# The state update of a gated recurrence: affine copy on ScalarE and product on GpSimd replaced by one more VectorE instruction

## The chip, the cores and the metric

The kernel runs on one core of a Trainium2 chip. The metric is the device time of one execution in microseconds. The kernel before took 2195.31 us, the median of 3 runs (2191.51 to 2196.2).

## The reference

Thirty-two samples `x` of 512 nodes by 128 features pass through four graph layers over one 512 x 512 adjacency matrix. Each layer adds its output to its input and normalises the rows. Layers 0 to 2 are a masked attention, a gated edge aggregation and a Chebyshev filter. Layer 3 is the one that the change touches, a gated recurrence of five steps:

```python
def step(h, _):
    m_in = jnp.einsum('nm,bmd->bnd', in_matrix, h)
    m_out = jnp.einsum('nm,bmd->bnd', out_matrix, h)
    av = jnp.concatenate([m_in, m_out], axis=-1)
    u3 = h @ u3_w.T + u3_b
    z = jax.nn.sigmoid(av @ w3_w.T + w3_b + u3)
    r = jax.nn.sigmoid(av @ w4_w.T + w4_b + u3)
    hv = jnp.tanh(av @ w5_w.T + w5_b + (r * h @ u5_w.T + u5_b))
    h = (1.0 - z) * h + z * hv
    return (h, None)
```

Everything is float32.

## The kernel before

Work is done in eight rounds of four samples. Each of the four slots s = 0 to 3 holds one sample with its own buffers, so that samples in different stages fill the engines together. Every engine runs its own list of stages in a fixed order. The table `SCHEDULE` gives each stage a length and, for ScalarE, VectorE and GpSimd, a lag behind TensorE. `body(engine)` lays the four slots beside each other, 7.30 us apart in a pair and 14.28 us between pairs, sorts by time and so writes out the order of each engine's instructions. The order is static: an instruction that waits on a semaphore holds up all that stands behind it on its engine. Each engine loops over the rounds with its own branch. Slots run over from one round into the next.

A step k (0 to 4) of the recurrence for one slot is kept transposed, features on partitions, 128 x 512 float32 per tile. Its instructions are these.

- TensorE multiplies the two halves of the state with the adjacency matrix (L1063, L1064, eight instructions). ScalarE casts the result (`gT_hi`, L552) and VectorE takes the remainder (`gT_lo`, L665).
- TensorE forms the r gate (L890 to L892), ScalarE takes its tanh (L556), and VectorE computes `rh` = (r + 1) * H (L839).
- TensorE forms the z gate (L1085 to L1087). In stage `v` ScalarE takes its tanh into `z_gate` (L560), then the affine copy `kept` = 0.5 - 0.5 * z_gate (L562). GpSimd multiplies `kept` by H (L425). With `z_gate` a tanh of half the argument, z is (z_gate + 1) / 2 and `kept` is (1 - z), then (1 - z) * H.
- TensorE adds the product with `rh` (L1093, two instructions). In stage `rh` ScalarE takes the tanh of the candidate into `h_new` (L566), VectorE forms (z_gate + 1) * h_new (L844), and then H = 0.5 * h_new + kept (L848).
- Stage `split`: ScalarE casts H into `xT_hi` (L570), and in stage `m` of the next step GpSimd takes the remainder `xT_lo` = H - xT_hi (L420).
- Stage `t`: TensorE transposes H in four pieces (L885 with operand H); ScalarE casts `nh_hi` (L575), VectorE takes `nh_lo` (L665); both feed L1063 and L1064 of the next step. After the last step VectorE adds the transposed state to X (L859) instead.

GpSimd also does the small square-root work of the normalisations (L388, L390), on which VectorE's L696 waits, and larger sums in layers 0 and 1 (L381, L383, L399, L407). `z_gate`, `h_new` and `rh` are parts of E[s], `kept` is a part of S[s], and H[s] a tile of its own, all in SBUF.

Of the kernel before, what the change touches and what calls it, by code (L numbers as in the profile page):

```python
# [25 lines left out]
ALU = mybir.AluOpType  # L26
ACT = mybir.ActivationFunctionType
# [3 lines left out]
SLOTS = 4  # L31
PAIRS = SLOTS // 2
STEPS = 5
# [107 lines left out]
def run(engine, stages, r, first=False, last=False):  # L141

    for name, s, behind in body(engine):
        if name in stages and not (first and behind) and not (last and not behind):
            stages[name](s, r - behind)
# [11 lines left out]
    + [f"{name}{k}" for k in range(STEPS) for name in ("m", "r", "z", "hv")])}  # L157
VECTOR = {name: n + 1 for n, name in enumerate(
    ["rsum", "elu_low1", "elu1", "src_bias", "self", "elu_low2", "elu2"]
    + [f"{name}{k}" for k in range(STEPS) for name in ("rh", "update", "h")])}  # L160
POOL = {name: n + 1 for n, name in enumerate(
    ["half_sum0", "edge_sum0", "std0", "rstd0", "bias1", "half_sum1", "edge_sum1", "sum_lo", "std1", "rstd1", "bias2",
     "std2", "rstd2"] + [f"{name}{k}" for k in range(STEPS) for name in ("h_lo", "kept")] + ["std3", "rstd3"])}
TURNS, XTS, GTS, NHS, PRODUCTS, VECTORS, POOLS = map(len, (TURNED, XT, GT, NH, PRODUCT, VECTOR, POOL))
NORMS = 4

# [1 line left out]
def build(nc, x, adj, q, k, v, Wi, bi, We, be, Wn, bn, Wm, bm, cheb_w, cheb_b,  # L168
# [7 lines left out]
    with ExitStack() as ctx:  # L176
# [3 lines left out]
        def sem(name):  # L180
            return ctx.enter_context(nc.semaphore(name))

        def sems(name, n=SLOTS):
            return [sem(f"{name}{i}") for i in range(n)]
# [34 lines left out]
        def per_slot(name, shape, dt=F32):  # L219
            return [sb(f"{name}{s}", shape, dt) for s in range(SLOTS)]  # L220
# [10 lines left out]
        S = per_slot("S", [P, 2, N])  # L231
        U = per_slot("U", [P, N])
        H = per_slot("H", [P, N])
# [31 lines left out]
        z_gate = [E[s][:, 1, :] for s in range(SLOTS)]  # L265
        h_new = [E[s][:, 2, :] for s in range(SLOTS)]
        rh = [E[s][:, 3, :] for s in range(SLOTS)]
        kept = [S[s][:, 1, :] for s in range(SLOTS)]


        s_adj, s_qk, s_gru, s_cheb, s_small = sem("s_adj"), sem("s_qk"), sem("s_gru"), sem("s_cheb"), sem("s_small")
# [18 lines left out]
        cheb_kept = sems("cheb_kept")  # L290
        lap_hi_ready = sems("lap_hi_ready", PAIRS)
        r_done, z_done, hv_done = sems("r_done"), sems("z_done"), sems("hv_done")
        keep_done = sems("keep_done")

        xT_lo_ready, gT_lo_ready, nh_lo_ready = sems("xT_lo_ready"), sems("gT_lo_ready"), sems("nh_lo_ready")
        cheb_lo_ready = sems("cheb_lo_ready")
# [4 lines left out]
        vector_done = sems("vector_done")  # L301
# [5 lines left out]
        pool_done = sems("pool_done")  # L307
# [49 lines left out]
        def _(pool):  # L357
# [57 lines left out]
            def stage_m(s, r, k):  # L415

                pool.wait_ge(xT_hi_ready[s], XT_HIS * r + XT_HI["x3" if k == 0 else f"h{k - 1}"])
                if k == 0:
                    pool.wait_ge(copied[s], 3 * r + 3)
                nc.gpsimd.tensor_tensor(xT_lo[s][:, :], H[s][:, :], xT_hi[s][:, :].bitcast(F32), ALU.subtract).then_inc(pool_done[s], 1)  # L420

            def stage_v(s, r, k):

                pool.wait_ge(keep_done[s], STEPS * r + k + 1)
                nc.gpsimd.tensor_tensor(kept[s], kept[s], H[s][:, :], ALU.mult).then_inc(pool_done[s], 1)  # L425

            stages = {"scores23": stage_scores23, "x1": stage_x1, "turn_xh": stage_turn_xh, "sums1": stage_sums1,
                      "cheb23": stage_cheb23}
            for n in range(NORMS):
                stages[f"spread{n}"] = lambda s, r, n=n: norm(s, r, n)  # L430
            for k in range(STEPS):
                stages[f"m{k}"] = lambda s, r, k=k: stage_m(s, r, k)
                stages[f"v{k}"] = lambda s, r, k=k: stage_v(s, r, k)
            run("gpsimd", stages, 0, first=True)
            with pool.Fori(1, ROUNDS) as r:
                run("gpsimd", stages, r)
# [3 lines left out]
        def _(act):  # L440
# [117 lines left out]
            def stage_v(s, r, k):  # L558
                act.wait_ge(product[s], PRODUCTS * r + PRODUCT[f"z{k}"])
                nc.scalar.activation(z_gate[s], psB[s][:, :], ACT.Tanh, scale=0.5, bias=z_bias[:, :]).then_inc(z_done[s], 1)  # L560
                act.wait_ge(z_done[s], STEPS * r + k + 1)
                nc.scalar.activation(kept[s], z_gate[s], ACT.Copy, scale=-0.5, bias=0.5).then_inc(keep_done[s], 1)  # L562

            def stage_rh(s, r, k):
                act.wait_ge(product[s], PRODUCTS * r + PRODUCT[f"hv{k}"])
# [6 lines left out]
            def stage_t(s, r, k):  # L572
# [4 lines left out]
            stages = {"x0": stage_x0, "query": stage_query, "scores01": stage_scores01, "scores23": stage_scores23,  # L577
                      "mix": stage_mix, "x1": stage_x1, "xh": stage_xh, "turn_xh": stage_turn_xh, "agg": stage_agg,
                      "sums1": stage_sums1, "self": stage_self, "x2": stage_x2, "cheb01": stage_cheb01, "cheb23": stage_cheb23,
                      "lap1": stage_lap1, "x3": stage_x3}  # L580
            for k in range(STEPS):
                stages[f"m{k}"] = lambda s, r, k=k: stage_m(s, r, k)
                stages[f"r{k}"] = lambda s, r, k=k: stage_r(s, r, k)
                stages[f"v{k}"] = lambda s, r, k=k: stage_v(s, r, k)
                stages[f"rh{k}"] = lambda s, r, k=k: stage_rh(s, r, k)
                if k < STEPS - 1:
                    stages[f"split{k}"] = lambda s, r, k=k: stage_split(s, r, k)
                    stages[f"t{k}"] = lambda s, r, k=k: stage_t(s, r, k)
# [6 lines left out]
        def _(dve):  # L595
# [245 lines left out]

            def stage_rh(s, r, k):
                dve.wait_ge(hv_done[s], STEPS * r + k + 1)
                nc.vector.scalar_tensor_tensor(out=h_new[s], in0=z_gate[s], scalar=1.0, in1=h_new[s],  # L844
                                               op0=ALU.add, op1=ALU.mult).then_inc(vector_done[s], 1)
                dve.wait_ge(vector_done[s], VECTORS * r + VECTOR[f"update{k}"])
                dve.wait_ge(pool_done[s], POOLS * r + POOL[f"kept{k}"])
                nc.vector.scalar_tensor_tensor(out=H[s][:, :], in0=h_new[s], scalar=0.5, in1=kept[s],  # L848
                                               op0=ALU.mult, op1=ALU.add).then_inc(vector_done[s], 1)

            def stage_t(s, r, k):
# [5 lines left out]
            def stage_last(s, r):  # L857
# [4 lines left out]
            stages = {"x0": stage_x0, "query": stage_query, "scores01": stage_scores01, "scores23": stage_scores23,  # L862
                      "sums0": stage_sums0, "x1": stage_x1, "xh": stage_xh, "gates": stage_gates, "turn_xh": stage_turn_xh,
                      "agg": stage_agg, "sums1": stage_sums1, "self": stage_self, "out1": stage_out1, "x2": stage_x2, "cheb01": stage_cheb01,
                      "cheb23": stage_cheb23, "lap1": stage_lap1, "lap_lo": stage_lap_lo, "lap2": stage_lap2, "x3": stage_x3, "last": stage_last}
# [3 lines left out]
            for k in range(STEPS):  # L869
                stages[f"m{k}"] = lambda s, r, k=k: stage_m(s, r, k)  # L870
                stages[f"r{k}"] = lambda s, r, k=k: stage_r(s, r, k)
                stages[f"rh{k}"] = lambda s, r, k=k: stage_rh(s, r, k)
                if k < STEPS - 1:
                    stages[f"t{k}"] = lambda s, r, k=k: stage_t(s, r, k)
# [273 lines left out]
```

## Time and profile before

| | |
|---|---|
| median of 3 runs | 2195.31 us (2191.51 to 2196.2) |
| span of the profiled execution | 2194.4 us |
| TensorE busy (matmuls) | 1938.3 us, 88% of the span |
| VectorE busy | 1709.0 us, 78% |
| ScalarE busy | 1182.5 us, 54% |
| GpSimd busy | 1027.3 us, 47% |
| mean granted TensorE clock | 0.952 of full speed |

The profiled execution is known by its span, from the first to the last instruction on the core; it lies within the runs' spread and 0.9 us under their median. Busy time of an engine is the time in which at least one of its instructions ran. Matmuls are pipelined, so TensorE's busy time counts overlapped ends. A duration on VectorE or GpSimd includes the time for which the instruction was held after its start. One round takes about 267 us; the round read here in detail runs from 1360 to 1630 us, with the loop's branch on VectorE at its end.

### The profile page before, as it was taken

How to read it: one execution, taken by the hardware profiler on the slowest of the kernel's cores; microseconds unless marked ns; L12 is line 12 of the kernel's file. 1: busy time of each engine (PE TensorE's matmuls, PEld its weight loads, DVE VectorE, ACT ScalarE, POOL GpSimd, SP SyncE). 2: the span in 40 equal slices, each digit the busy share in tenths (PEclk: the TensorE clock that was granted, in tenths of full speed). 3: DMA queues.
4: the chain of work that ended last, by engine and by line, in shares of the span. 5: the costliest groups of instructions: out<-in, count | busy, mean ns of one | idle time of the engine just before them, and what ended most of it. 6: DMA issues, size and time to landing. Idle time of an engine off the chain costs nothing.

```text
span 2194.4 us, 26908 instructions
## 1 busy us (share of the span) xinstructions
PE 1938.3 (88%) x8891; PEld 1418.6 (65%) x8891; DVE 1709.0 (78%) x3821; ACT 1182.5 (54%) x2177; POOL 1027.3 (47%) x812
## 2 busy tenths in 40 slices
PE   3998989899897998879988899888998889888897
PEld 2576765777556775567755777557765577656675
DVE  6977688866798668986689866997679876698767
ACT  1545665366553665436654466544765446554464
POOL 2634456344463444624456344553455535455344
PEclk6999999999999999989999899999999999999998
DMA  2000010000100001000010000100000000000000
GB/s 64 1 1 1 1 39 0 1 1 1 40 0 1 1 1 40 0 1 0 1 40 1 1 1 1 39 1 1 1 14 27 1 1 1 21 20 1 1 1 20
DMA packets 13512, 21.29 MB, mean 10 GB/s; under 512 B 2720, under 2 KB 5024, under 8 KB 13216
## 3 DMA queue, kind: packets, MB, share of 16 engines
q1 hardware_dynamic: 10768, 18.68, 2.6%
q8 instruction: 86, 1.41, 0.3%
q10 hardware_dynamic: 2576, 0.53, 0.1%
q14 instruction: 82, 0.67, 0.1%
HBM read 10.82 MB, written 8.39 MB: 9 GB/s over the span
## 4 chain that ended last, share of the span: by engine, by line
PE 47%; DVE 29%; POOL 7%; ACT 7%; issue 6%; DMA 2%; SPq 0%; POOLq 0%; DVEq 0%; ACTq 0%
DVE X L696 5%; PE psA L1063 5%; PE psA L1064 5%; PE psB L890 4%; PE psB L892 3%; PE psB L891 3%; PE psA L885 3%; DVE H L848 3%; PE psA L1093 3%; DVE E L752 3%; DVE stat L675 3%; DVE E L844 2%; PE psA L890 2%; POOL rstd L390 2%; PE psA L891 2%
## 5 line engine op out<-in xcount | busy, mean ns | idle before, releaser
L425 POOL TENSOR_TENSOR S<-S,H 128x512 f32<-128x512 f32 x160 | 215.8, 1349 | 489.1 <-ACT S L562 489.1
L1063 PE MATMUL psA<-adjT_hi,nh_hi 128*128 128x512 f32 x640 | 273.7, 428 | 0.0
L1064 PE MATMUL psA<-adjT_hi,nh_lo 128*128 128x512 f32 x640 | 260.5, 407 | 0.0
L420 POOL TENSOR_TENSOR xT_lo<-H,xT_hi 128x512 fp32r<-128x512 f32 x160 | 240.4, 1510 | 32.8 <-ACT xT_hi L570 22.0
L381 POOL TENSOR_TENSOR S<-E 128x1024 f32<-128x1024 f32 x64 | 152.8, 2388 | 172.3 <-DVE E L710 119.1
L696 DVE TENSOR_SCALAR X<-X,mv,rstd 128x128 f32<-128x128 f32 x512 | 214.6, 482 | 16.2 <-POOL rstd L390 16.2
L388 POOL TENSOR_TENSOR rstd<-mv,eps_cols 128x4 f32<-128x4 f32 x128 | 49.3, 385 | 378.0 <-DVE mv L689 378.0
L844 DVE SCALAR_TENSOR_TENSOR E<-E 128x512 f32<-128x512 f32 x160 | 148.9, 931 | 95.3 <-ACT E L566 94.7
L665 DVE TENSOR_TENSOR nh_lo<-psA,nh_hi 128x512 fp32r<-128x512 f32 x128 | 88.0, 687 | 137.1 <-ACT nh_hi L575 137.1
L848 DVE SCALAR_TENSOR_TENSOR H<-E,S 128x512 f32<-128x512 f32 x160 | 165.2, 1032 | 9.3
L1093 PE MATMUL psA<-E,u5T 128*128 128x512 f32 x320 | 165.6, 599 | 0.0
L665 DVE TENSOR_TENSOR gT_lo<-psA,gT_hi 128x512 fp32r<-128x512 f32 x192 | 131.1, 683 | 43.3 <-ACT gT_hi L552 32.2
L560 ACT ACTIVATE E<-psB,z_bias 128x512 f32<-128x512 f32 x160 | 110.1, 688 | 83.1 <-PE psB L1087 69.7
L390 POOL TENSOR_TENSOR rstd<-rstd,neg_half 128x4 f32<-128x4 f32 x128 | 148.3, 1158 | 10.0
L1063 PEld LDWEIGHTS psA<-adjT_hi,nh_hi 128*128 128x128 f32 x640 | 125.9, 197 | 34.3 <-issue 3.8
L556 ACT ACTIVATE E<-psB,r_bias 128x512 f32<-128x512 f32 x160 | 110.4, 690 | 68.2 <-PE psB L892 65.8
L1064 PEld LDWEIGHTS psA<-adjT_hi,nh_lo 128*128 128x128 f32 x640 | 125.7, 196 | 31.2 <-issue 3.8
L552 ACT CAST gT_hi<-psA 128x512 fp32r<-128x512 f32 x160 | 93.8, 586 | 84.8 <-PE psA L1064 84.8
L839 DVE SCALAR_TENSOR_TENSOR E<-E,H 128x512 f32<-128x512 f32 x160 | 109.7, 686 | 33.1 <-ACT E L556 31.3
L570 ACT CAST xT_hi<-H 128x512 fp32r<-128x512 f32 x128 | 78.9, 617 | 85.7 <-DVE H L848 85.7
L984 PE MATMUL psA<-E,U 128*128 128x512 f32 x256 | 116.6, 598 | 9.5 <-DVE E L752 9.2
L885 PE MATMUL psA<-ident,X 128*128 128x128 f32 x384 | 72.3, 320 | 59.5 <-DVE X L696 59.5
(224 smaller groups left out, 5473.3 us busy)
## 6 DMA issues: line engine op xcount, KB each, us to landing
xin<-in_x SPq DMA_DIRECT2D x32, 256.0 KB, 2.7
out<-X SPq DMA_DIRECT2D x32, 256.0 KB, 2.0
E<-in_adj SPq DMA_DIRECT2D x1, 1024.0 KB, 6.0
E<-in_L_gnn_w_w SPq DMA_DIRECT2D x3, 128.0 KB, 7.0
E<-in_L_gnn_weight SPq DMA_DIRECT2D x1, 192.0 KB, 6.0
E<-in_L_gnn_u_w SPq DMA_DIRECT2D x2, 64.0 KB, 6.6
Wm_sb<-in_L_gnn_Wm ACTq DMA_DIRECT2D x1, 128.0 KB, 6.4
E<-in_L_gnn_q SPq DMA_DIRECT2D x1, 64.0 KB, 5.7
```

The lines of the kernel that those rows point to most:

```text
L381: nc.gpsimd.tensor_tensor(S[s][:, :, :], E[s][:, 0:2, :], E[s][:, 2:4, :], ALU.add).then_inc(pool_done[s], 1)
L390: nc.gpsimd.tensor_tensor(rstd[s][:, :], rstd[s][:, :], neg_half[:, :], ALU.pow).then_inc(pool_done[s], 1)
L420: nc.gpsimd.tensor_tensor(xT_lo[s][:, :], H[s][:, :], xT_hi[s][:, :].bitcast(F32), ALU.subtract).then_inc(pool_done[s], 1)
L425: nc.gpsimd.tensor_tensor(kept[s], kept[s], H[s][:, :], ALU.mult).then_inc(pool_done[s], 1)
L665: return nc.vector.tensor_tensor(lo, src, hi.bitcast(F32), ALU.subtract)
L696: last = nc.vector.tensor_scalar(X[s][:, t, :], X[s][:, t, :], mv[s][:, 0, t:t + 1], rstd[s][:, t:t + 1], ALU.subtract, ALU.mult)
L844: nc.vector.scalar_tensor_tensor(out=h_new[s], in0=z_gate[s], scalar=1.0, in1=h_new[s], op0=ALU.add, op1=ALU.mult).then_inc(vector_done[s], 1)
L848: nc.vector.scalar_tensor_tensor(out=H[s][:, :], in0=h_new[s], scalar=0.5, in1=kept[s], op0=ALU.mult, op1=ALU.add).then_inc(vector_done[s], 1)
L885: last = nc.tensor.transpose(dst[:, t * P:(t + 1) * P], src(t), ident[:, :])
L1063: nc.tensor.matmul(psA[s][:, :], hi, adjT_hi[:, m, :], start=(m == 0), stop=False)
L1064: last = nc.tensor.matmul(psA[s][:, :], lo, adjT_hi[:, m, :], start=False, stop=(exact and m == TILES - 1))
L1093: nc.tensor.matmul(psA[s][:, :], U5[:, :], rh[s], start=False, stop=True).then_inc(product[s], 1)
```

## The change

L562 and L425 go, with the semaphore between them and the stage `v` on GpSimd. VectorE computes h_new - H in place, then (z_gate + 1) times that, then H = 0.5 * that + H. The schedule table, and with it the order of all stages, stays as it was. The counts that number VectorE's and GpSimd's instructions are adapted (`VECTOR` gains `diff`, `POOL` loses `kept`).

```diff
@@ scalar, stage_v
                 nc.scalar.activation(z_gate[s], psB[s][:, :], ACT.Tanh, scale=0.5, bias=z_bias[:, :]).then_inc(z_done[s], 1)
-                act.wait_ge(z_done[s], STEPS * r + k + 1)
-                nc.scalar.activation(kept[s], z_gate[s], ACT.Copy, scale=-0.5, bias=0.5).then_inc(keep_done[s], 1)
@@ gpsimd
-            def stage_v(s, r, k):
-
-                pool.wait_ge(keep_done[s], STEPS * r + k + 1)
-                nc.gpsimd.tensor_tensor(kept[s], kept[s], H[s][:, :], ALU.mult).then_inc(pool_done[s], 1)
@@ vector, stage_rh
                 dve.wait_ge(hv_done[s], STEPS * r + k + 1)
+                nc.vector.tensor_tensor(h_new[s], h_new[s], H[s][:, :], ALU.subtract).then_inc(vector_done[s], 1)
+                dve.wait_ge(vector_done[s], VECTORS * r + VECTOR[f"diff{k}"])
+                dve.wait_ge(z_done[s], STEPS * r + k + 1)
                 nc.vector.scalar_tensor_tensor(out=h_new[s], in0=z_gate[s], scalar=1.0, in1=h_new[s],
                                                op0=ALU.add, op1=ALU.mult).then_inc(vector_done[s], 1)
                 dve.wait_ge(vector_done[s], VECTORS * r + VECTOR[f"update{k}"])
-                dve.wait_ge(pool_done[s], POOLS * r + POOL[f"kept{k}"])
-                nc.vector.scalar_tensor_tensor(out=H[s][:, :], in0=h_new[s], scalar=0.5, in1=kept[s],
+                nc.vector.scalar_tensor_tensor(out=H[s][:, :], in0=h_new[s], scalar=0.5, in1=H[s][:, :],
                                                op0=ALU.mult, op1=ALU.add).then_inc(vector_done[s], 1)
```

## Rows read from the trace of the kernel before

**Rows 1.** The page: busy time of the engines, and the chain by engine and line.
```profile
PE 1938.3 (88%) x8891; PEld 1418.6 (65%) x8891; DVE 1709.0 (78%) x3821; ACT 1182.5 (54%) x2177; POOL 1027.3 (47%) x812
...
PE 47%; DVE 29%; POOL 7%; ACT 7%; issue 6%; DMA 2%; SPq 0%; POOLq 0%; DVEq 0%; ACTq 0%
DVE X L696 5%; PE psA L1063 5%; PE psA L1064 5%; PE psB L890 4%; PE psB L892 3%; PE psB L891 3%; PE psA L885 3%; DVE H L848 3%; PE psA L1093 3%; DVE E L752 3%; DVE stat L675 3%; DVE E L844 2%; PE psA L890 2%; POOL rstd L390 2%; PE psA L891 2%
```
**Rows 2.** Busy time of VectorE, ScalarE, TensorE and GpSimd in two stretches (us).
```profile
1360.00:1395.00 35.00, 27.96 (x114) 17.92 (x112) 30.82 (x83) 19.19 (x33) 17.07 (x15) 1.00 0.16 48
...
1527.00:1630.00 103.00, 101.94 (x436) 75.34 (x435) 65.85 (x83) 69.23 (x117) 46.95 (x33) 1.00 0.00 1
```
**Rows 3.** Groups by line and shape, whole span: busy us, mean ns | idle before.
```profile
L848 DVE SCALAR_TENSOR_TENSOR H<-E,S 128x512 f32<-128x512 f32 x160 | 165.2, 1032 | 9.3
L844 DVE SCALAR_TENSOR_TENSOR E<-E 128x512 f32<-128x512 f32 x160 | 148.9, 931 | 95.3 <-ACT E L566 94.7
...
L562 ACT ACTIVATE S<-E 128x512 f32<-128x512 f32 x160 | 101.0, 631 | 5.1
...
L420 POOL TENSOR_TENSOR xT_lo<-H,xT_hi 128x512 fp32r<-128x512 f32 x160 | 240.4, 1510 | 32.8 <-ACT xT_hi L570 22.0 <-ACT H L548 10.7
L425 POOL TENSOR_TENSOR S<-S,H 128x512 f32<-128x512 f32 x160 | 215.8, 1349 | 489.1 <-ACT S L562 489.1
```
**Rows 4.** Waits: total us, times, longest; the last from 1530 to 1630 us.
```profile
POOL xT_lo L420 <- ACT xT_hi L570: 22.0, 8, 2.7
...
ACT E L566 <- PE psA L1093: 13.0, 49, 1.0
...
PEld psA L885 <- DVE H L848: 3.5, 5, 1.1
```
**Rows 5.** Timeline, GpSimd and VectorE, step 0 of slot 1: start, duration (us).
```profile
1537.24 1.30 POOL L425 TENSOR_TENSOR S<-S,H 128x512 f32<-128x512 f32 x1 [3.35 <-ACT S L562]
1538.50 1.74 POOL L420 TENSOR_TENSOR xT_lo<-H,xT_hi 128x512 fp32r<-128x512 f32 x1
...
1539.12 1.66 DVE L848 SCALAR_TENSOR_TENSOR H<-E,S 128x512 f32<-128x512 f32 x1
```
**Rows 6.** Timeline around step 2 of slot 1, on all four engines.
```profile
1585.60 0.61 ACT L570 CAST xT_hi<-H 128x512 fp32r<-128x512 f32 x1
...
1585.74 0.98 DVE L844 SCALAR_TENSOR_TENSOR E<-E 128x512 f32<-128x512 f32 x1 [2.27 <-ACT E L566]
1586.76 0.69 DVE L848 SCALAR_TENSOR_TENSOR H<-E,S 128x512 f32<-128x512 f32 x1
...
1590.24 1.74 POOL L420 TENSOR_TENSOR xT_lo<-H,xT_hi 128x512 fp32r<-128x512 f32 x1
...
1588.22 0.60 PE L885 MATMUL psA<-ident,H 128*128 128x128 f32 x4
...
1595.98 0.66 PE L885 MATMUL psA<-ident,H 128*128 128x128 f32 x4 [0.66 <-DVE H L848]
```
**Rows 7.** Timeline around step 3 of slot 1, on ScalarE, VectorE and TensorE.
```profile
1611.70 0.62 ACT L570 CAST xT_hi<-H 128x512 fp32r<-128x512 f32 x1 [0.50 <-DVE H L848]
1612.23 0.68 ACT L566 ACTIVATE E<-psA,hv_bias 128x512 f32<-128x512 f32 x1
...
1612.94 0.69 DVE L844 SCALAR_TENSOR_TENSOR E<-E 128x512 f32<-128x512 f32 x1 [1.27 <-ACT E L566]
1613.66 0.69 DVE L848 SCALAR_TENSOR_TENSOR H<-E,S 128x512 f32<-128x512 f32 x1
...
1614.60 0.60 PE L885 MATMUL psA<-ident,H 128*128 128x128 f32 x4
```
**Rows 8.** Timeline, VectorE and TensorE, where TensorE ends its round (step 4).
```profile
1636.09 0.69 DVE L839 SCALAR_TENSOR_TENSOR E<-E,H 128x512 f32<-128x512 f32 x1
1637.07 1.12 DVE L696 TENSOR_SCALAR X<-X,mv,rstd 128x128 f32<-128x128 f32 x4 [0.30 <-POOL rstd L390]
...
1640.99 0.49 PE L890 MATMUL psB<-gT_hi,Gw_hi 128*128 128x512 f32 x1 [2.34 <-issue]
```

More of the change, by code:

```diff
@@ L159 @@
     ["rsum", "elu_low1", "elu1", "src_bias", "self", "elu_low2", "elu2"]
-    + [f"{name}{k}" for k in range(STEPS) for name in ("rh", "update", "h")])}
+    + [f"{name}{k}" for k in range(STEPS) for name in ("rh", "diff", "update", "h")])}
 POOL = {name: n + 1 for n, name in enumerate(
     ["half_sum0", "edge_sum0", "std0", "rstd0", "bias1", "half_sum1", "edge_sum1", "sum_lo", "std1", "rstd1", "bias2",
-     "std2", "rstd2"] + [f"{name}{k}" for k in range(STEPS) for name in ("h_lo", "kept")] + ["std3", "rstd3"])}
+     "std2", "rstd2"] + [f"h_lo{k}" for k in range(STEPS)] + ["std3", "rstd3"])}
 TURNS, XTS, GTS, NHS, PRODUCTS, VECTORS, POOLS = map(len, (TURNED, XT, GT, NH, PRODUCT, VECTOR, POOL))
@@ L267, in build @@
         rh = [E[s][:, 3, :] for s in range(SLOTS)]
-        kept = [S[s][:, 1, :] for s in range(SLOTS)]
         s_adj, s_qk, s_gru, s_cheb, s_small = sem("s_adj"), sem("s_qk"), sem("s_gru"), sem("s_cheb"), sem("s_small")
@@ L292, in build @@
         r_done, z_done, hv_done = sems("r_done"), sems("z_done"), sems("hv_done")
-        keep_done = sems("keep_done")
         xT_lo_ready, gT_lo_ready, nh_lo_ready = sems("xT_lo_ready"), sems("gT_lo_ready"), sems("nh_lo_ready")
@@ L432, in _ @@
                 stages[f"m{k}"] = lambda s, r, k=k: stage_m(s, r, k)
-                stages[f"v{k}"] = lambda s, r, k=k: stage_v(s, r, k)
             run("gpsimd", stages, 0, first=True)
```

## The prediction, made before the changed kernel ran

> **What bounds the kernel now.** I read the page first: no engine is full over the span, TensorE comes nearest with 88%, VectorE follows with 78%, and the chain that ended last lies on TensorE for 47% and on VectorE for 29% [rows 1]. So the bound changes by stage. The busy time by stretch says where. In the recurrence, 1527 to 1630 us of the round read here, TensorE is busy for 101.94 of 103 us and VectorE for 65.85; in the 35 us in which the last steps overlap the next samples' first layer, VectorE is busy for 30.82 and TensorE for 27.96 [rows 2]. Sixteen of a round's twenty state updates lie in the first kind of stretch, four in or beside the second.
>
> Then the groups that the change touches [rows 3]. L844 and L848 take 0.93 and 1.03 us on average, though an undisturbed one takes 0.69 [rows 6, 7]. The timeline shows the rest as a hold by GpSimd. L848 starts at 1539.12 while L420 runs; L420 ends at 1540.24, L848 at 1540.78, 0.54 later [rows 5]. The reverse holds too: L420 started at 1538.50 beside L844 and took 1.74 us, where L425 in front of it, undisturbed, took 1.30. Whoever comes second waits for the other's whole instruction. The Trainium skill, "SBUF — State Buffer", section on SBUF's two separate sides, calls this pair of ports an exclusive lock and not a shared bandwidth; by a mere sharing a late overlap would cost tenths and the collisions counted below would cost about a third as much. By that rule, the trace agrees.
>
> The chain passes through L848 for 3% and L844 for 2% of the span [rows 1], 66 and 44 us, or some 64 and 47 of 160 instances at their means. The moment at which H is ready matters in about 4 cases of 10.
>
> **What goes.** L562, 160 x 0.631 = 101 us of ScalarE, and L425, 160 x 1.349 = 216 us of GpSimd [rows 3]. Neither engine is the bound, so what counts is what stood behind them. L566 waited for its product only 49 times in 160 [rows 4]; in most others it followed L562, and comes up to 0.63 earlier. L420 waited for its xT_hi in a step after the first only 8 times [rows 4]; otherwise it had been queued, mostly behind L425. In [rows 5] it starts as L425 ends, and so runs into L848. Without L425 it runs at once when xT_hi is there.
>
> **What comes.** 160 subtractions of two SBUF tiles. No row shows this very form; the nearest is L839, which also reads E and H and writes E, 0.69 us [rows 8]. It cannot be below nothing; with a GpSimd instruction in the way it takes up to 1.66, as L848 does [rows 5]. I take 0.69, and 0.72 on the path, the distance of the two dependent starts 1612.94 and 1613.66 [rows 7]. The chain candidate tanh to H was two instructions, 0.72 + 0.69 = 1.41 undisturbed and 0.93 + 1.03 = 1.96 on average; it becomes three, 0.72 + 0.72 + 0.69 = 2.13 undisturbed. The waits on z_done and on the subtraction's own count cost nothing more: L560 stands ahead of L566 on ScalarE, so z is older than the candidate; were that order gone, up to one 0.69 tanh would be added. Behind the subtraction on VectorE stand nh_lo, gT_lo and L839 of other slots, which TensorE waits for; where VectorE has gaps they hide it, 37 of 103 us in the recurrence.
>
> Undisturbed, then, H would come 0.17 later than the mean of now, less the earlier L566: about even. What decides is which triples meet an L420. Place by place, per round:
>
> Step 0. In [rows 5] L844 and L848 were both held. The new triple starts after L420 is through: 0.97 of hold and up to 0.63 of ScalarE go, 0.72 comes, so H is some 0.9 earlier. But TensorE can only regain what it waits for H: 3.5 us in five weight-load waits of the whole recurrence [rows 4], of which a part is the ordinary gap between two loads; I reckon with 2. I book 0.4 of it here, as the waits seen in [rows 6] take most of it later: **-0.4**.
>
> Step 2, slot 1. L844 starts at 1585.74 and H is ready at 1587.45; TensorE transposes it at 1588.22 [rows 6], 0.77 of slack. The cast L570 of slot 0 ends at 1586.21. Its L420 ran only at 1590.24; unqueued it asks at 1586.3, gets the ports when the subtraction ends at 1586.43, and holds them for 1.30 to 1587.73. The middle instruction then ends 0.54 later, at 1588.27, and H at 1588.99: 1.5 later, 0.8 beyond the slack. The next slots repeat the pattern (each L420 now comes 0.07 after the cast of the slot before, in the midst of the triple), where before they met one, too; the last of them had TensorE waiting 0.66 [rows 6]. Between -0.7, if the L420s slip through, and +1.5. I take **+1.0**, nearer to the upper end because the gap between the triples there, about 0.6, is less than the 1.3 of an L420.
>
> Step 3. The cast of slot 0 (L570) stands ahead of slot 1's tanh (L566). It ends at 1612.32, so L420 would run 1612.39 to 1613.69, exactly where the subtraction wants to start, 1612.94 [rows 7]. It ends at 1614.23, H at 1615.67 instead of 1614.35, and TensorE wanted it at 1614.60. Slot 0's H is some 0.2 earlier (its L844 waited for L425), so +1.1 at the upper end; -0.9 would be all that is left of TensorE's waits. I take **+0.8**.
>
> Step 1 I book at nothing: its slots lie further apart, so H comes 0.7 later without a collision and the slack of [rows 6], 0.77, covers it; if that slack is gone there, each slot adds up to 0.7, which belongs to rival (c).
>
> The end of the round. VectorE comes to L839 at 1636.09 with no wait in front of it; TensorE's L1093 waits for L839, its loop branch for L1093, and it restarts 2.34 later [rows 8]. The whole added 0.7 passes to TensorE there, and 0.4 more two slots on, where VectorE's wait of 0.30 for L390 [rows 8] hides part of a 0.7. Against it, L425 no longer holds VectorE's short instructions in that stretch, about 0.4. **+0.7**, between +0.2 and +1.1.
>
> Sum: -0.4 + 1.0 + 0.8 + 0.7 = +2.1 per round, x 8 = +17 us. The span becomes 2194.4 + 17 = 2211; the median of the runs lies 0.9 above the span, which makes 2212.
>
> **The rivals.** (a) Faster. The L420s, no longer behind L425, finish before the triples or fall into gaps; ScalarE's 101 us and the early tanh come through. TensorE then regains the 2.0 us per round, the end of the round costs 0.4: -1.6 x 8 = -13, 2182. It decides if the subtraction starts 1.3 us or more after the cast of the slot before has ended. For it: 0.58 us of holding per pair of L844 and L848 on average [rows 3]. Against it: the distances in [rows 6, 7].
>
> (b) Even, the two cancelling: 2195.
>
> (c) Every added instruction is paid. Where H is on the chain it costs 0.72 and nothing comes earlier: 64 x 0.72 = +46, 2241. For it: twenty dependent instructions per round more. Against it: the holds by L425 surely go. The Trainium skill, "VectorE: DVE Perf Modes", rules for kernel authors, says to keep the count of VectorE instructions down, since each pays for its own pipeline drain; it speaks against the change and would make it this case. The trace has the rule's price, 0.72 between dependent starts, but it is paid only on the path.
>
> (d) VectorE becomes the bound throughout: 160 x 0.69 = 110 us more, 2305. It has 22% idle, so hardly.
>
> (e) The change does nothing (the removed work was all covered, the new too): 2195, hardly to be told from (b).
>
> **How the numbers follow.** A measurement of this kernel can tell about 0.2%, 4.4 us. The forecast has 0.50, with 2200 to 2226 of its own (the ends of its terms give +3.4 x 8 = +27 at most); (a) 0.22, (b) and (e) 0.15, (c) 0.11, (d) 0.02. Faster by over 0.2% has 0.22, within 0.2% has 0.15 and a hundredth of the forecast's low end, 0.16, slower 0.62. The range goes from 2183, which takes in nearly half of (a), to 2232, towards (c).
>
> **What would show it.** Right: VectorE's busy time up by 60 to 110 us; L848 near 0.7 on average, the middle instruction well above 0.8, held by L420 and by nothing else; L420 starting 0.07 after the cast and waiting for L570 in most of its 160 instances; TensorE's waits for H (L885) longer than 3.5 us in the recurrence; rounds about 2 us longer. Wrong: the subtraction and the other two near 0.69 throughout, TensorE's waits for H shorter, the end of the round unmoved; then it is (a). A longer TensorE wait without any hold on VectorE would be (c).

## The result, and the profile after

| | before | after |
|---|---|---|
| median on the same chip | 2193.41 us (4 runs, 2190.44 to 2196.2) | 2206.76 us (4 runs, 2205.09 to 2211.16) |
| ratio after / before | | 1.0062 [1.0044, 1.008] |
| profiled execution: its time, its span | 2196.2 us, 2194.4 us | 2211.16 us, 2209.4 us |
| mean granted TensorE clock | 0.952 | 0.953 |

The changed kernel is slower by 0.6%. The forecast was 2212 us; the median is 5 us under it. Against these four runs of before (one more than stood ahead of the prediction) the change adds 13 us, where the forecast had 17. A round, between two of TensorE's loop branches, took 268.2 us on average over six rounds before and takes 270.2 now: 2.0 us more, eight times.

The edit moves the lines of the code. L834 is now the subtraction, L837 the product with z_gate + 1, L840 the last instruction that writes H; L829 is `rh` (L839 before), L418 `xT_lo` (L420), L560 `xT_hi` (L570), L556 the candidate's tanh (L566), L877 the transposes (L885), L1085 the product with `rh` (L1093), L882 the r gate (L890), L686 the normalisation (L696).

The page of after: busy time, and the chain by engine and by line [rows 1].

```profile
PE 1939.3 (88%) x8891; PEld 1421.2 (64%) x8891; DVE 1757.7 (80%) x3981; ACT 1092.7 (49%) x2017; POOL 793.0 (36%) x652
PE 48%; DVE 35%; issue 6%; ACT 5%; POOL 4%; DMA 2%; SPq 0%; POOLq 0%; DVEq 0%; ACTq 0%
DVE X L686 6%; PE psA L1055 5%; PE psA L1056 5%; PE psA L1085 4%; PE psB L882 4%; PE psB L884 4%; PE psB L883 3%; DVE E L834 3%; DVE E L837 3%; PE psA L877 3%; DVE stat L665 3%; DVE E L742 3%; PE psA L882 2%; DVE H L840 2%; PE psA L884 2%
```

GpSimd lost 234 us of work and ScalarE 90, VectorE gained 48.7. The chain moved with it: VectorE's share went from 29% to 35%, GpSimd's from 7% to 4%, ScalarE's from 7% to 5%. Work was taken from engines that were not the limit and put on one that is next to it.

The groups of after that answer to [rows 3]: busy us, mean ns, idle time before.

```profile
L834 DVE TENSOR_TENSOR E<-E,H 128x512 f32<-128x512 f32 x160 | 133.2, 832 | 87.7 <-ACT E L556 87.0
...
L837 DVE SCALAR_TENSOR_TENSOR E<-E 128x512 f32<-128x512 f32 x160 | 126.4, 790 | 5.5
...
L840 DVE SCALAR_TENSOR_TENSOR H<-E,H 128x512 f32<-128x512 f32 x160 | 110.7, 692 | 5.4
```

```profile
L418 POOL TENSOR_TENSOR xT_lo<-H,xT_hi 128x512 fp32r<-128x512 f32 x160 | 215.0, 1346 | 649.4 <-ACT xT_hi L560 633.8 <-ACT H L540 15.3
```

The last instruction is now never held (0.692 us). The first is held by 0.14 on average and the second by 0.10, though these three are the same size as L829 at 0.686. The pair of before took 314 us in sum, the triple takes 370. The remainder L418 has become shorter (1.510 before, 1.346 now): it used to run into VectorE's instructions too, and now comes first more often. Above 0.8 us are 48 of the triple's 480 instructions (32 subtractions, 16 products), and in each of them a remainder L418 ends. Of the pair's 320 it was 152. The time above 0.69 us each fell from 93 us to 39. The change is slower with less than half of the holding, so its amount alone can't be the reason; where it falls must be.

The waits of after [rows 4]: us in total, times, longest. First the whole span.

```profile
POOL xT_lo L418 <- ACT xT_hi L560: 633.8, 128, 14.1
...
PEld psA L877 <- DVE H L840: 67.2, 63, 5.1
```

Then the recurrence of one round alone, 1541 to 1644 us.

```profile
POOL xT_lo L418 <- ACT xT_hi L560: 79.3, 16, 14.1
...
PEld psA L877 <- DVE H L840: 5.8, 6, 1.4
...
PE psA L877 <- DVE H L840: 2.6, 5, 0.9
```

GpSimd stands ready when each cast of steps 1 to 4 ends, 128 times, where before it was late all but 8 times. TensorE's weight loads wait for H for 5.8 us in this stretch instead of 3.5, and over the span for 67.2 us; in the trace of before that sum is 42.9. That last sum is worth following: in the experiments below the kernels at 2197 us and more have 51 to 67 us of it, the others 24 to 41. Among those others it does not give the order (e1: 39.0 us at 2192, e8: 40.7 at 2179).

How a hold looks, in step 2 of slots 0 and 1 [rows 6] (start, duration, wait):

```profile
1598.27 0.61 ACT L560 CAST xT_hi<-H 128x512 fp32r<-128x512 f32 x1
...
1598.40 0.69 DVE L834 TENSOR_TENSOR E<-E,H 128x512 f32<-128x512 f32 x1 [2.17 <-ACT E L556]
...
1598.96 1.29 POOL L418 TENSOR_TENSOR xT_lo<-H,xT_hi 128x512 fp32r<-128x512 f32 x1 [9.05 <-ACT xT_hi L560]
...
1599.13 1.67 DVE L837 SCALAR_TENSOR_TENSOR E<-E 128x512 f32<-128x512 f32 x1
...
1600.83 0.69 DVE L840 SCALAR_TENSOR_TENSOR H<-E,H 128x512 f32<-128x512 f32 x1
...
1601.58 0.66 PE L877 MATMUL psA<-ident,H 128*128 128x128 f32 x4 [0.53 <-DVE H L840]
```

The cast of slot 0 ends at 1598.88, GpSimd starts 0.08 later in the midst of slot 1's triple, and the triple's second instruction ends when GpSimd is through and 0.55 more has passed. H comes at 1601.52, and TensorE, which had stood idle for it for 0.53 us, transposes it at 1601.58. In step 3 the same thing catches the subtraction [rows 7], on VectorE:

```profile
1626.16 1.27 DVE L834 TENSOR_TENSOR E<-E,H 128x512 f32<-128x512 f32 x1 [1.27 <-ACT E L556]
1627.47 0.69 DVE L837 SCALAR_TENSOR_TENSOR E<-E 128x512 f32<-128x512 f32 x1
1628.19 0.69 DVE L840 SCALAR_TENSOR_TENSOR H<-E,H 128x512 f32<-128x512 f32 x1
```

and on GpSimd:

```profile
1625.62 1.27 POOL L418 TENSOR_TENSOR xT_lo<-H,xT_hi 128x512 fp32r<-128x512 f32 x1 [14.10 <-ACT xT_hi L560]
```

Where in the round the 2.0 us arise can be read from the moments at which TensorE starts the first weight load for the transposes of the H of a given step and slot. I took them relative to those of the round's first transposes of the recurrence (step 0, slot 0), and subtracted the same distances in the trace of before. Medians over six rounds in us; from round to round they differ by less than 0.1 up to step 3 and by 0.2 to 0.4 in step 4; minus is earlier. A column names the step and slot whose H is transposed; what step 0 did to slots 1 to 3 is seen at the first transposes of step 1.

| marker | step 1, slot 0 | step 1, slot 3 | step 2, slot 3 | step 3, slot 3 | step 4, slot 1 |
|---|---|---|---|---|---|
| after | -0.89 | -0.83 | +0.11 | +1.21 | +1.41 |

So step 0 gives 0.9, step 2 takes 0.9 and step 3 takes 1.1, and the rest comes towards the end of the round.

### The profile page after: what moved, and what is told of

Its sections match the earlier page's. It is cut to its first block, busy times and chain, and to the rows that moved or that the text cites. A ratio compares the mean times of both kernels' runs of the same rounds, so it can differ in the third digit from the quotient of the medians.

```text
span 2209.4 us, 26706 instructions
## 1 busy us (share of the span) xinstructions
PE 1939.3 (88%) x8891; PEld 1421.2 (64%) x8891; DVE 1757.7 (80%) x3981; ACT 1092.7 (49%) x2017; POOL 793.0 (36%) x652
## 3 DMA queue, kind: packets, MB, share of 16 engines
q8 instruction: 86, 1.41, 0.3%
## 4 chain that ended last, share of the span: by engine, by line
PE 48%; DVE 35%; issue 6%; ACT 5%; POOL 4%; DMA 2%; SPq 0%; POOLq 0%; DVEq 0%; ACTq 0%
DVE X L686 6%; PE psA L1055 5%; PE psA L1056 5%; PE psA L1085 4%; PE psB L882 4%; PE psB L884 4%; PE psB L883 3%; DVE E L834 3%; DVE E L837 3%; PE psA L877 3%; DVE stat L665 3%; DVE E L742 3%; PE psA L882 2%; DVE H L840 2%; PE psA L884 2%
## 5 line engine op out<-in xcount | busy, mean ns | idle before, releaser
L418 POOL TENSOR_TENSOR xT_lo<-H,xT_hi 128x512 fp32r<-128x512 f32 x160 | 215.0, 1346 | 649.4 <-ACT xT_hi L560 633.8
L686 DVE TENSOR_SCALAR X<-X,mv,rstd 128x128 f32<-128x128 f32 x512 | 212.4, 476 | 9.5 <-POOL rstd L388 9.5
L834 DVE TENSOR_TENSOR E<-E,H 128x512 f32<-128x512 f32 x160 | 133.2, 832 | 87.7 <-ACT E L556 87.0
L1085 PE MATMUL psA<-E,u5T 128*128 128x512 f32 x320 | 164.2, 595 | 0.0
L560 ACT CAST xT_hi<-H 128x512 fp32r<-128x512 f32 x128 | 79.3, 619 | 129.3 <-DVE H L840 128.3
L556 ACT ACTIVATE E<-psA,hv_bias 128x512 f32<-128x512 f32 x160 | 110.4, 690 | 53.9 <-PE psA L1085 53.8
L829 DVE SCALAR_TENSOR_TENSOR E<-E,H 128x512 f32<-128x512 f32 x160 | 109.7, 686 | 31.5 <-ACT E L548 30.5
L877 PE MATMUL psA<-ident,H 128*128 128x128 f32 x640 | 100.1, 279 | 36.4 <-DVE H L840 36.4
L837 DVE SCALAR_TENSOR_TENSOR E<-E 128x512 f32<-128x512 f32 x160 | 126.4, 790 | 5.5
L877 PEld LDWEIGHTS psA<-ident,H 128*128 128x128 f32 x640 | 75.6, 142 | 84.1 <-DVE H L840 67.2
```

Source lines behind the costliest of these rows:

```text
L686: last = nc.vector.tensor_scalar(X[s][:, t, :], X[s][:, t, :], mv[s][:, 0, t:t + 1], rstd[s][:, t:t + 1], ALU.subtract, ALU.mult)
L834: nc.vector.tensor_tensor(h_new[s], h_new[s], H[s][:, :], ALU.subtract).then_inc(vector_done[s], 1)
L877: last = nc.tensor.transpose(dst[:, t * P:(t + 1) * P], src(t), ident[:, :])
L1085: nc.tensor.matmul(psA[s][:, :], U5[:, :], rh[s], start=False, stop=True).then_inc(product[s], 1)
```

## The experiments

The theory after the result: an L420 (I keep the name of before for GpSimd's remainder of H) that runs at once when its cast is done meets the next slot's triple in steps 2 and 3, and the hold of one engine by the other delays H. The rivals: the third instruction costs because it is longer whatever GpSimd does (path length), or the loss arises at the round's end. Ratios are against runs of the before kernel on the same chip (medians 2192.19 us for e1 to e4, 2196.21 for e5 to e8, 2194.85 for e9 and e10); 0.1% is 2.2 us. This table holds all of them, with the weight loads' waits for H over the whole span (us, of that line of psA) and TensorE's lags as above.

| kernel | median us | ratio | waits for H | step 1, slot 0 | step 2, slot 3 | step 3, slot 3 | step 4, slot 1 |
|---|---|---|---|---|---|---|---|
| before | 2193.41 | 1 | 42.9 | 0 | 0 | 0 | 0 |
| after | 2206.76 | 1.0062 [1.0044, 1.008] | 67.2 | -0.89 | +0.11 | +1.21 | +1.41 |
| e1_step0 | 2192.09 | 0.9998 [0.9981, 1.0015] | 39.0 | -0.89 | -0.90 | -0.91 | -0.95 |
| e2_steps23 | 2206.37 | 1.006 [1.0039, 1.0081] | 66.6 | 0 | +0.90 | +2.00 | +1.82 |
| e3_step4 | 2198.07 | 1.0022 [1.0006, 1.0038] | 51.3 | 0 | 0 | +0.01 | +0.49 |
| e4_after_small_rem | 2181.01 | 0.9941 [0.9919, 0.9962] | 37.4 | -0.89 | -1.89 | -2.02 | -1.67 |
| e5_before_small_rem | 2180.09 | 0.9933 [0.9912, 0.9954] | 25.7 | -0.90 | -2.02 | -2.67 | -2.95 |
| e6_defer | 2180.39 | 0.9927 [0.991, 0.9943] | 39.0 | -0.90 | -1.89 | -2.03 | -1.84 |
| e7_defer_old4 | 2178.01 | 0.9914 [0.9896, 0.9931] | 36.5 | -0.90 | -1.89 | -2.02 | -2.19 |
| e8_product_dve | 2179.48 | 0.9922 [0.9906, 0.9939] | 40.7 | -0.73 | -0.79 | -1.09 | -1.11 |
| e9_defer_step2_only | 2197.56 | 1.0008 [0.9992, 1.0023] | 51.6 | -0.89 | -1.90 | -0.84 | -0.67 |
| e10_product_dve_defer | 2174.14 | 0.9897 [0.9874, 0.9921] | 24.4 | -0.73 | -1.84 | -2.60 | -2.67 |

### The change in some steps only: e1, e2, e3

The edit in short, its second part told in words:

```diff
+NEW = (0,)        # e2: (2, 3); e3: (4,)
@@ vector, stage_rh; scalar and gpsimd, stage_v
+if k in NEW: the three instructions of the change, no stage_v
+else: the old form
```

> The change at step 0 of the recurrence alone; steps 1 to 4 keep the affine copy and GpSimd's product. Theory (what decides is whether a GpSimd remainder L420 meets the three VectorE instructions): at step 0 the L420s get out of the way, TensorE's transposes of H come about 0.4 us (slot 1) to 0.7 us (slots 2, 3) earlier per round, so 8 x 0.7 = 5 to 6 us faster: 2188 us (2184 to 2191). Rival (every added instruction is paid on the path, 0.72 us where H is awaited): three of the four slots at step 0 await H, so later, up to 8 x 0.7 = 6 us slower: 2199 us.

e1 gave 2192.09 us, 0.9998 [0.9981, 1.0015], 1 us over my range. In its trace step 0 brings the full 0.9 us and the lag stays at -0.9 up to step 4; the median doesn't show the 7 us that this would make in eight rounds. Past the recurrence the lag differs widely from round to round (at the next round's first transposes it lies between -5.4 and +1.2 in this trace), so where it is given back stays open. As an event in the recurrence the gain is shown, as a gain in time it is not.

> The change at steps 2 and 3 alone. Theory: this is where the L420s run into the triples of the next slot; in the trace of the full change the lag of TensorE grows there by 1.1 us at step 2 (less 0.2 regained) and 1.1 us at step 3, per round: 8 x 1.8 = 14 us slower than before: 2207 us (2202 to 2212), as slow as the full change. If the lag seen there only gave back what step 0 had gained (slack, not cost), it would be about 8 x 1.0 = 8 us slower: 2201 us.

2206.37 us, 1.006 [1.0039, 1.0081], as expected. These two steps alone are as slow as the whole change. They cost 0.90 and 1.10 us per round at TensorE.

> The change at step 4 alone, the last one, beside the next samples' first layer. Theory: the added 0.7 us passes through L839 to TensorE's branch at the end of the round: 8 x 0.7 = 6 us slower than before: 2199 us (2196 to 2203). Rival (the stretch has room: GpSimd's hold on VectorE's short instructions is gone, and TensorE idles there anyway): within 3 us of before, 2191 to 2196 us.

2198.07 us, 1.0022 [1.0006, 1.0038], as expected: 5.9 us over the 2192.19 of the before kernel on that chip, 0.7 per round. On VectorE the step's three instructions, the last of which is shown, and `rh` follow each other without a gap, and behind them the normalisation has no wait for GpSimd left, which was 0.30 before [rows 8]:

```profile
1638.80 0.69 DVE L858 SCALAR_TENSOR_TENSOR H<-E,H 128x512 f32<-128x512 f32 x1
1639.41 0.68 DVE L844 SCALAR_TENSOR_TENSOR E<-E,H 128x512 f32<-128x512 f32 x1
1640.01 1.11 DVE L701 TENSOR_SCALAR X<-X,mv,rstd 128x128 f32<-128x128 f32 x4
```

Against before the three add up to -0.1, +14.2 and +5.9 us, 20 in sum; the whole change costs 13. With intervals of 3 to 5 us each, and with step 1 tried nowhere by itself, that is no contradiction, and no exact sum either.

### The collisions taken away: e4 and e5

GpSimd's remainder of steps 1 to 4 works on 4 of the 512 columns, in the changed kernel (e4) and in that of before (e5); the rest of `xT_lo` is left out.

```diff
-nc.gpsimd.tensor_tensor(xT_lo[s][:, :], H[s][:, :], ...)
+w = N if k == 0 else 4
+nc.gpsimd.tensor_tensor(xT_lo[s][:, 0:w], H[s][:, 0:w], ...)
```

> The full change, but GpSimd's remainder L420 of steps 1 to 4 works on 4 of 512 columns (the other columns keep the remainder of step 0; this part of the computation is left out). It still runs at the same place with the same signals. Theory: L420 is what holds the three instructions; without it they take 0.69 us each, the lags at steps 2 and 3 go: 2206.8 - 8 x 2 = 2191 us (2186 to 2196). Rival (latency of the third instruction alone): nobody waits for the remainder itself, so the time stays within 3 us of the changed kernel: 2204 to 2210 us.

2181.01 us, 0.9941 [0.9919, 0.9962]. All three instructions of the triple take 0.69 us. I had expected 2191 (2186 to 2196) and missed by 10: what I had attributed to the three instructions themselves was also hold. The groups of e4:

```profile
L841 DVE SCALAR_TENSOR_TENSOR H<-E,H 128x512 f32<-128x512 f32 x160 | 110.8, 692 | 5.4
L838 DVE SCALAR_TENSOR_TENSOR E<-E 128x512 f32<-128x512 f32 x160 | 110.7, 692 | 5.5
L835 DVE TENSOR_TENSOR E<-E,H 128x512 f32<-128x512 f32 x160 | 110.3, 689 | 88.2 <-ACT E L557 87.1
```

> The kernel before with the same reduction of L420 to 4 of 512 columns in steps 1 to 4 (the rest of the remainder keeps step 0's values). Partner of the changed kernel with the small remainder (2181 us). Theory (the two-instruction form suffers from L420 too, but only behind L425; L425 and its wait stay): TensorE gets back most of its 2 us of waits for H per round, so 2192 - 8 x 1.8 = 2178 us (2173 to 2183), and the three-instruction form without collisions stands at most 6 us above it. Rival (L420 hurts only since the change): 2189 to 2194 us.

2180.09 us, 0.9933 [0.9912, 0.9954], as expected. The groups of e5: L845, the pair's first, is still held by the product that GpSimd keeps (0.84), the second is not.

```profile
L845 DVE SCALAR_TENSOR_TENSOR E<-E 128x512 f32<-128x512 f32 x160 | 134.8, 843 | 101.7 <-ACT E L567 101.7
L849 DVE SCALAR_TENSOR_TENSOR H<-E,S 128x512 f32<-128x512 f32 x160 | 111.0, 694 | 9.3
```

The two ratios lie 0.0008 apart, within their intervals. Without the long remainder the change costs nothing that can be told; with it, 0.6%. "Path length" alone falls as the cause of the 13 us. The comparison is not quite even, as e5 keeps the holds by the product. The lags do show it, though: e4 stands 0.65 us behind e5 after step 3 and 1.3 behind in step 4.

### The collisions moved: e6, e7 and e9

The remainder is computed whole, but later. In step 3 GpSimd waits, before the remainder of slots 0 to 2, until slot 3's H of step 2 is written; in step 4 until the next slot's H of step 3 is. Each wait makes the remainders fall behind the triples.

```diff
 pool.wait_ge(xT_hi_ready[s], ...)
+if k in (3, 4) and s < 3:
+    pool.wait_ge(vector_done[3 if k == 3 else s + 1],
+                 VECTORS * r + VECTOR[f"h{k - 1}"])
```

> The full change, with the whole remainder, but GpSimd starts L420 later where the triples are dense: in step 3 slots 0 to 2 wait until slot 3's H of step 2 is done, in step 4 until the next slot's H of step 3 is done. Nothing else changes. Theory: the collisions at steps 2 and 3 go, the remainder has several us of room: most of what the small remainder gave, 2206 - 8 x 1.8 = 2192 us (2184 to 2197). Rival (an early remainder is needed, TensorE would now wait for it at its first use): 2206 us or more.

2180.39 us, 0.9927 [0.991, 0.9943]: 1.3% faster than the changed kernel, 12 us better than expected and below my range, and as good as e4, in which nearly all of the work is left out. GpSimd runs four remainders in a row after the last triple of step 2:

```profile
1582.66 5.05 POOL L420 TENSOR_TENSOR xT_lo<-H,xT_hi 128x512 fp32r<-128x512 f32 x4 [16.83 <-DVE H L842]
```

and what VectorE does ahead of and during those 5 us:

```profile
1581.89 0.69 DVE L842 SCALAR_TENSOR_TENSOR H<-E,H 128x512 f32<-128x512 f32 x1
1582.70 0.69 DVE L657 TENSOR_TENSOR nh_lo<-psA,nh_hi 128x512 fp32r<-128x512 f32 x1
1583.31 0.68 DVE L657 TENSOR_TENSOR gT_lo<-psA,gT_hi 128x512 fp32r<-128x512 f32 x1
1585.00 0.69 DVE L657 TENSOR_TENSOR nh_lo<-psA,nh_hi 128x512 fp32r<-128x512 f32 x1 [1.01 <-ACT nh_hi L567]
```

These read one operand from PSUM and take 0.68 to 0.69 us, GpSimd or not. In none of the twelve traces does one of VectorE's 1068 instructions with an operand in PSUM take more than 0.76 us, though over 500 of them ran beside GpSimd in each. Those held had all their operands in SBUF; two tiles are not needed for it: the normalisation of X, which reads one tile (L696 before), takes 0.34 us as a median and up to 2.39, with a GpSimd instruction ending in each long one. In the groups of e6 the triple is free; `rh`, which also reads two SBUF tiles, has taken over a little (0.725 instead of 0.686).

```profile
L831 DVE SCALAR_TENSOR_TENSOR E<-E,H 128x512 f32<-128x512 f32 x160 | 116.1, 725 | 31.6 <-ACT E L550 30.7
...
L839 DVE SCALAR_TENSOR_TENSOR E<-E 128x512 f32<-128x512 f32 x160 | 110.7, 692 | 5.5
L836 DVE TENSOR_TENSOR E<-E,H 128x512 f32<-128x512 f32 x160 | 110.5, 691 | 88.1 <-ACT E L558 87.0
```

> As the deferred remainder, but with the old form (affine copy and GpSimd product) at step 4, where the added instruction was measured at 5.9 us. Theory: 6 us under the deferred one, 2186 us (2179 to 2191), faster than both kernels. Rival (the parts share their slack): no better than the kernel before, 2192.

e7 takes the pair and GpSimd's product back in step 4 alone: 2178.01 us, 0.9914 [0.9896, 0.9931]. It lies 0.13% under e6 with overlapping intervals; the lag in step 4 is 0.35 us better. The part at the round's end is there, but small once the collisions are gone.

> The full change with only the first of the two deferrals: the L420s that follow step 2 (those of step 3, slots 0 to 2) wait until slot 3's H of step 2 is done; those of step 4 start as early as in the change. By the traces, the collisions after step 2 cost 2.0 us per round and those after step 3 the remaining 1.2. Theory (the two places add): 2206.8 - 8 x 2.0 = 2191 us (2187 to 2195), 10 us above the kernel with both deferrals. Rival (one of the places carries all, the other has slack): 2180 or 2206.

In e9 only the wait of step 3 is kept, the one that frees step 2's triples (in the diff `k == 3` in place of `k in (3, 4)`). 2197.56 us, 1.0008 [0.9992, 1.0023], over my range of 2187 to 2195. The lag is -1.90 after step 2, as in e6, and then shrinks to -0.84 after step 3. At TensorE the two places are worth 2.0 and 1.2 us per round, 16 and 10 us in sum, as I had expected. By ratios, step 2's collisions cost 0.54% (12 us) and those of step 3 another 0.81% (18 us). Why the time splits the other way is open.

Whether the same wait would help the kernel of before can't be tried in this form: on GpSimd the remainder stands ahead of the product on which the awaited H depends, and the two would wait for each other. It wasn't tried in another.

### Another place for the third instruction: e8 and e10

ScalarE's `kept` stays, its product with H is made by VectorE, not GpSimd, and ahead of the wait for the candidate's tanh. VectorE has three instructions per step as in the change, but only two behind the tanh. GpSimd's stage `v` and the wait for it go as in the change, which the lines below do not show.

```diff
@@ vector, stage_rh
+dve.wait_ge(keep_done[s], STEPS * r + k + 1)
+nc.vector.tensor_tensor(kept[s], kept[s], H[s][:, :], ALU.mult)
 dve.wait_ge(hv_done[s], STEPS * r + k + 1)
```

> Three VectorE instructions as in the change, but another third one: the affine copy L562 stays on ScalarE and kept x H moves from GpSimd to VectorE, where it runs before the candidate's tanh is waited for, so that tanh to H has two instructions. L425 is gone and L420 no longer queued, as in the change. Theory (collisions with L420 at steps 2 and 3 decide): it keeps about half of the loss, 2200 us (2195 to 2206). Rival (only the length of the path from tanh to H counts): as fast as before or faster, 2186 to 2193. Rival (VectorE's load counts, wherever it lies): as slow as the change, 2206.

2179.48 us, 0.9922 [0.9906, 0.9939]. My theory had 2200: collisions alone should decide, and this form has as many. It has. The groups of e8:

```profile
L840 DVE SCALAR_TENSOR_TENSOR E<-E 128x512 f32<-128x512 f32 x160 | 130.6, 816 | 8.8 <-ACT E L560 8.2
L843 DVE SCALAR_TENSOR_TENSOR H<-E,S 128x512 f32<-128x512 f32 x160 | 126.3, 789 | 5.5
...
L838 DVE TENSOR_TENSOR S<-S,H 128x512 f32<-128x512 f32 x160 | 115.7, 723 | 42.1 <-ACT S L556 42.1
```

The three sum to 373 us, where the changed kernel's triple sums to 370, and yet e8 is 1.4% faster than that kernel. The holds are alike in number (48 instructions above 0.8 us in both) and in place: in both kernels it is the updates of slots 1 to 3 in steps 2 and 3 that a remainder holds. Step 2 of slot 1 in e8, on VectorE and on GpSimd; the changed kernel had 1.67 there too:

```profile
1578.17 1.67 DVE L843 SCALAR_TENSOR_TENSOR H<-E,S 128x512 f32<-128x512 f32 x1
```

```profile
1578.00 1.30 POOL L420 TENSOR_TENSOR xT_lo<-H,xT_hi 128x512 fp32r<-128x512 f32 x1 [9.39 <-ACT xT_hi L564]
```

So my theory was too simple. "Path length" by itself was wrong too (e4 against e5). The table of lags fits that the two act together, the third instruction using up the slack and the holds then reaching TensorE. At step 3, slot 3, the third instruction behind the tanh costs 2.3 us with the collisions (after against e8) and 0.6 without (e6 against e10, below); the collisions cost 3.2 us in the change and 1.5 in e8.

> The product on VectorE ahead of the tanh, with both deferrals. Without collisions the form of the update should hardly matter, as the two kernels with the small remainder showed (2181 and 2180): 2179 us (2175 to 2182). If the product on VectorE won by its shorter path alone, it gains again what the deferral took from the change, down to 2170 or less.

e8 with e6's two waits. 2174.14 us, 0.9897 [0.9874, 0.9921]: 1.0% under the kernel of before and 1 us below my range of 2175 to 2182, but not the 2170 of a shorter path that wins alone. It is the fastest median of all, with an interval that overlaps those of e7 and e8, and, like e6, e7 and e8, faster than both kernels while computing all of it. Its two instructions behind the tanh are free of holds (groups of e10):

```profile
L840 DVE TENSOR_TENSOR S<-S,H 128x512 f32<-128x512 f32 x160 | 114.6, 716 | 48.9 <-ACT S L558 48.4
L845 DVE SCALAR_TENSOR_TENSOR H<-E,S 128x512 f32<-128x512 f32 x160 | 110.7, 692 | 5.5
L842 DVE SCALAR_TENSOR_TENSOR E<-E 128x512 f32<-128x512 f32 x160 | 109.8, 686 | 8.1 <-ACT E L562 8.1
```

Put side by side, ratios to before:

| instructions behind the tanh | with the collisions | without |
|---|---|---|
| two, product on GpSimd | 1 | 0.9933 (e5; the product still holds) |
| three (the change) | 1.0062 | 0.9941 (e4), 0.9927 (e6) |
| two, product on VectorE ahead of the tanh | 0.9922 (e8) | 0.9897 (e10) |

With collisions, three instead of two behind the tanh cost 1.4% (after against e8), without them 0.3% (e6 against e10). Removing the collisions is worth 1.35% to the change and 0.25% to e8. The 1.4% and the 1.35% are clear of the intervals; the 0.3% and the 0.25% are not, and for them the lags above are the better witness.

## Why the prediction was right, and where its sizes were off

The forecast, its sign and its mechanism held: 2206.76 against 2212, rounds longer by 2.0 us against 2.1, H later at TensorE through GpSimd's remainders that no longer queue behind L425.

- **What goes.** Right. L556 now waits for its product 98 times (49 before), GpSimd for the cast 128 times (8 before). ScalarE's 90 us and GpSimd's 234 bought nothing that the time shows (e4 against e5).
- **The subtraction's price.** Taken as 0.69, bounds nothing to 1.66. Free of GpSimd it takes 0.689 (e4); it averages 0.832. VectorE's busy time rose by 48.7 us, below the 60 to 110 that I had named as a sign of being right: as the triple's holds replaced larger ones of the pair (L848 went from 1.03 to 0.69), less was added than an instruction's worth.
- **Step 0, -0.4.** At TensorE it was -0.9, the whole gain of H, as the table of lags and e1 show. The reasoning that TensorE could only regain 0.4 of it there was wrong for the event, yet nothing of it is in e1's time.
- **Step 2, +1.0.** It was +0.9 with the change in all steps; of slot 1, with no help from step 0 (e2), the weight load was 1.1 late and the first transpose itself 0.7, where I had 0.8 for the latter.
- **Step 3, +0.8.** It was +1.1, the upper end. The subtraction was held in the order worked out: the cast, 0.08 later GpSimd's 1.27, then 0.54 of the subtraction.
- **Step 1, nothing.** The lag moved by 0.06 from step 1's slot 0 to its slot 3; the step was not tried by itself.
- **End of the round, +0.7.** e3 gives 5.9 / 8 = 0.7, with an interval of 0.2 to 1.0.
- **What would show it.** Held by L418 and by nothing else, yes; but the middle instruction's mean is 0.790 and not well above 0.8, and the subtraction is held more (0.832): in step 3 it is the one that is met. VectorE's busy time missed as well, as said. The rest came as named: L840 at 0.692, L418 starting 0.08 after the cast, TensorE's wait in the recurrence 5.8 us against 3.5.

That 2.1 and 2.0 lie so close is partly luck. Step 0 was booked at less than half of its gain at TensorE and step 3 at 0.3 too little, which nearly cancel; and run by themselves, steps 0, 2 with 3, and 4 make 20 us, not 13. Two figures of the working are off without effect: the upper ends of the terms, with step 0 at its -0.4, add up to 3.3 and not 3.4, and 27 us on 2195 make 2222 and not 2226.

What I did not see is the size of what lay in the collisions altogether. I counted the change's effect as a balance of some tenths in each step around a state that I took as given. e4, e5 and e6 show 0.7% to be had in that state: the kernel of before was itself slowed by them. Rival (a), 2182 if the remainders fall beside the triples, turned out to be a right price for a condition that the change does not bring but that a wait does: e6 ran in 2180. Rival (c), 2241, and (d), 2305, are refuted by the result itself, and (c)'s mechanism, that every added instruction is paid, by e4 and e5.

The Trainium skill, "SBUF — State Buffer", in its section on SBUF's two separate sides, says that a VectorE instruction with two SBUF inputs and a GpSimd instruction that reads SBUF take the ports that they share one at a time, as a lock held for the whole instruction. By that rule the second waits for the end of the first, and the traces agree: 1.27 beside a remainder of 1.27 that began 0.54 earlier, 1.67 beside one of 1.29 that began 0.17 earlier. The Trainium skill, "VectorE: DVE Perf Modes", rules for kernel authors, would keep the number of instructions down; here the traces don't bear it out as it stands: e8 has 160 more of them than the kernel of before and is 0.8% faster. They stand where VectorE had been waiting: the idle time in front of the update was 95.3 us before, and in e8 it is 42.1 in front of the product and 8.8 behind it.

## What to carry to other kernels

Work that is taken off an engine with time to spare need not be a gain, and it can be a loss: here it was also what held the next instruction back from a bad moment. If two engines exclude each other at SBUF, look at who starts when, put GpSimd's long instructions where VectorE works from PSUM (two semaphore waits on GpSimd did that in e6 and gave 1.3%), and keep the extra instruction ahead of the last operand's arrival, not behind it. Judge a hold by the slack of the one who waits for the result, not by its length: three instructions of 370 us in sum, some 40 us of it holding, went with 13 us more than before in one order and with 17 us less in another.

## What the runs showed of the hardware

- A hold is for the other engine's whole instruction and goes both ways: VectorE's 0.69 became 1.27 and 1.67, GpSimd's 1.30 became 1.74 [rows 5].
- With one operand in PSUM VectorE was not held: 0.69 us each beside 5.05 us of GpSimd (e6). With one tile, in SBUF, it was: 0.34 us became up to 2.39 (L696 before).
- GpSimd's subtraction of 4 columns took 0.22 us on average in e4 and 0.36 in e5, from the groups; with 512 columns it takes 1.35. In e5 it stands right behind the product; whether the extra comes from that was not tried.
- A gain of 0.9 us per round in the middle of a round (e1) need not arrive at its end. Why is open.
